# Self-attention's scaled values written in order, root estimates on GpSimd, and eight weight pieces moved to the last stage

## The chip, the core and the metric

The kernel runs on one core of a Trainium2 chip, as one program. The core has TensorE (PE, matrix products into PSUM), VectorE (DVE), ScalarE (ACT), GpSimd (POOL) and SyncE (SP, which only issues transfers and waits). The engines run side by side and wait for each other on semaphores. The metric is the time of one execution on the device in microseconds, as the median of several runs.

## The reference

A layer of a perceiver for 32 sequences of 32 queries of width 1024 (1024 rows in all), with a context of 257 rows of width 256 for each sequence. Cut to what matters:

```python
x = x + cross_attention(layernorm(x), ctx)        # 16 heads, latent width 256
# self-attention with quantized linears ("bitlinear")
h = layernorm(x)
def bitlinear(x, w, g):
    xn = x / sqrt(mean(x * x) + 1e-6) * g
    return int8_quant(xn) @ ternary_quant(w).T
q, k, v = (bitlinear(h, w, g) for each of wq, wk, wv)
x = x + bitlinear(softmax(q k^T / 8) v, wo, go)
# feed-forward with block-scaled operands: blocks of 32 along the last axis
h = layernorm(x)
x = x + mx(silu(mx(h) @ mxw(w_gate).T) * (mx(h) @ mxw(w_up).T)) @ mxw(w_down).T
```

`mx` and `mxw` scale a block of 32 by a power of two taken from its largest magnitude and round to a few bits; `mxw` is the coarser one for weights. So every weight of the feed-forward part has to be quantized in the kernel, and every norm needs 1 / sqrt of a value per row.

## The kernel before

The rows are worked on in 8 tiles (NT) of 128. The program is a sequence of blocks, each with one instruction stream per engine, and a block starts when all engines have ended the one before. In every stream the order is the order of the code. Waits are written out as `wait_ge` on a semaphore; a `Signal` is one of them with its unit and head start, and an `Order` is VectorE's own semaphore with which it waits for its earlier results.

Stage 1, `fold_and_query`: layer norm of x (lines 485 to 502, two tiles a round; ScalarE's Sqrt in line 554, VectorE's reciprocal and one Newton step in `inverse_root`, line 125), turned by TensorE; weights folded head by head (lines 621 to 640) and queries made (line 651). Beside it VectorE quantizes the weights of the down projection in 32 pieces of 128x1024 (`piece`, line 506, with `magnitudes`, `largest`, `block_scales`, `shift` and `rounded`), which SyncE loads and stores to `down_q`; between the pieces SyncE loads the next stage's inputs (`first.load`, line 444). ScalarE sums the magnitudes of the attention weights (line 597) and stores the queries (line 603). At the end VectorE sums what ScalarE has left (line 532) and TensorE and VectorE make the weights' means.

Stage 2, `cross_attention`, is not touched by the diff.

Stage 3, `cross_out`: per tile the output product (line 1362), the residual, a layer norm, its RMS norm (ScalarE's Square in line 1258), the multiplication by the root on VectorE (line 1341) and by the three gains on GpSimd (line 1224), and int8 rounding on VectorE (`to_int8`, lines 233 to 245). VectorE also makes four ternary weight tiles (`ternary`, line 1285) in each tile. TensorE turns the rounded values (line 1373) behind the next tile's product.

Stage 4, `self_attention`: a loop of `step(t, u, tiles)`, in which tile t is projected and scored, tile t - 1 gets its output (RMS root, gain, int8, product of line 1813, residual of line 1688) and tile t - 2 its layer norm and block scaling (`mx_units`, line 248, then `times_scale`, line 274, which multiplies fp8 units by their block's scale). `times_scale` walks the units in order and writes the transposed order that TensorE wants. The two Sqrt of ScalarE stand in lines 1529 and 1549, with Exp in line 1571. TensorE's keys' projection waits for the residual (`x2_ready`, line 1762).

Stage 5, `feed_forward`: 64 steps (8 column groups of 8 tiles). TensorE makes gate and up (line 2049) into one of four pairs of PSUM banks, ScalarE applies Silu (line 1962), VectorE multiplies and block-scales (lines 1996 to 2005), GpSimd multiplies with the scale (line 279, behind a small add in line 1939 that only holds its place), ScalarE copies into `mid` (line 1953). Then, as the last part, TensorE turns `mid` and multiplies with the 32 pieces of `down` (lines 2066 and 2077), which were loaded in four parts.

## Time and profile before

| what | value |
|---|---|
| time, median of 3 runs | 1824.75 us (1824.27 to 1824.98) |
| time of the profiled execution | 1828.86 us |
| its span, first to last instruction | 1826.8 us |
| TensorE matmul busy | 1447.9 us (79%) |
| VectorE busy | 1340.6 us (73%) |
| ScalarE busy | 697.1 us (38%) |
| GpSimd busy | 144.0 us (8%) |
| granted TensorE clock, mean | 0.884 of full speed |

The spans and waits all come from the one profiled execution, which is 4.1 us above the median. The stages lie at about 0 to 307, 307 to 861, 861 to 1123, 1123 to 1449 and 1449 to the end, the last with its final part from 1685 on. A row of the timeline gives an instruction or a run of equal ones with start and length; in square brackets stands how long the engine was idle before it and what ended that.

### The profile page before, as it was taken

How to read it: one execution, taken by the hardware profiler on the slowest of the kernel's cores; microseconds unless marked ns; L12 is line 12 of the kernel's file. 1: busy time of each engine (PE TensorE's matmuls, PEld its weight loads, DVE VectorE, ACT ScalarE, POOL GpSimd, SP SyncE). 2: the span in 40 equal slices, each digit the busy share in tenths (PEclk: the TensorE clock that was granted, in tenths of full speed). 3: DMA queues.
4: the chain of work that ended last, by engine and by line, in shares of the span. 5: the costliest groups of instructions: out<-in, count | busy, mean ns of one | idle time of the engine just before them, and what ended most of it. 6: DMA issues, size and time to landing. Idle time of an engine off the chain costs nothing. (4 is left out here: it accounts for less than half of the span.)

```text
span 1826.8 us, 25292 instructions
## 1 busy us (share of the span) xinstructions
PE 1447.9 (79%) x6792; PEld 874.1 (48%) x6792; DVE 1340.6 (73%) x2522; ACT 697.1 (38%) x1353; POOL 144.0 (8%) x167
## 2 busy tenths in 40 slices
PE   3999931677878877885999993877665299999999
PEld 3994411465665556563444441444344144444554
DVE  5888887899999999993388884457775578887111
ACT  3113421556666756762032332444344133333100
POOL 0000000000000000000113222000000033333000
PEclk9559975889998999897999996889887599999999
DMA  5889973553654465356354626000010254130111
GB/s 182 303 277 318 336 250 117 190 186 97 209 188 164 148 215 185 105 203 242 122 195 150 225 95 232 24 30 29 29 57 29 107 193 165 66 114 0 46 57 57
DMA packets 118420, 271.09 MB, mean 148 GB/s; under 512 B 11184, under 2 KB 40272, under 8 KB 115696
## 3 DMA queue, kind: packets, MB, share of 16 engines
q1 hardware_dynamic: 94192, 196.18, 31.1%
q10 hardware_dynamic: 24192, 74.46, 11.3%
q8 instruction: 19, 0.31, 0.1%
q14 instruction: 17, 0.14, 0.0%
HBM read 203.26 MB, written 60.85 MB: 145 GB/s over the span
## 5 line engine op out<-in xcount | busy, mean ns | idle before, releaser
L1362 PE MATMUL psum<-big,lat 128*128 128x512 f32 x512 | 223.7, 598 | 16.4 <-DMA lat<-latent_d 16.4
L2049 PE MATMUL psum<-gu,x 128*128 128x512 bf16 x1024 | 223.3, 382 | 12.2 <-DMA gu<-gate_up_q 9.9
L1074 PE MATMUL psum<-at_t,kr 128*128 128x512 f32 x256 | 137.8, 689 | 41.6 <-ACT at_t L959 41.6
L2049 PEld LDWEIGHTS psum<-gu,x 128*128 x1024 | 100.7, 98 | 134.6 <-issue 15.5
L1362 PEld LDWEIGHTS psum<-big,lat 128*128 128x128 f32 x512 | 97.8, 192 | 137.1 <-issue 137.1
L1055 PE MATMUL psum<-kr_t,qs 128*128 128x257 f32 x512 | 117.7, 382 | 9.2 <-ACT qs L919 5.0
L1739 PE MATMUL psum<-big,xq_t 128*128 128x512 bf16 x384 | 101.8, 426 | 27.2 <-DVE x L1688 21.6
L1224 POOL TENSOR_TENSOR xn<-hn,gains 128x1024 f32<-128x1024 f32 x24 | 59.2, 2496 | 745.5 <-DVE hn L1341 745.5
L651 PE MATMUL psum<-big 128*128 128x512 f32 x256 | 113.1, 605 | 0.8 <-ACT big L573 0.8
L2077 PE MATMUL psum<-down,mt 128*128 128x512 bf16 x512 | 111.1, 379 | 0.2
L1055 PEld LDWEIGHTS psum<-kr_t,qs 128*128 128x128 f32 x512 | 95.5, 190 | 33.0 <-issue 15.2
L1074 PEld LDWEIGHTS psum<-at_t,kr 128*128 128x128 f32 x256 | 53.2, 219 | 106.7 <-issue 102.2
L1953 ACT ACTIVATE mid<-mq 128x512 bf16 (+1 forms) x64 | 40.3, 630 | 143.5 <-POOL mq L279 143.5
L1086 PE MATMUL psum<-cx,kckv 128*128 128x128 f32 x512 | 67.0, 298 | 26.1 <-ACT cx L968 26.1
L2022 DVE TENSOR_TENSOR x<-psum,x 128x512 f32<-128x512 f32 x16 | 10.3, 686 | 103.4 <-PE psum L2077 103.4
L1086 PEld LDWEIGHTS psum<-cx,kckv 128*128 128x128 f32 x512 | 65.5, 213 | 32.6 <-issue 31.0
L651 PEld LDWEIGHTS psum<-big 128*128 128x128 f32 x256 | 49.7, 195 | 63.5 <-issue 62.5
L1739 PEld LDWEIGHTS psum<-big,xq_t 128*128 (+1 forms) x384 | 41.1, 108 | 79.8 <-issue 48.3
L2077 PEld LDWEIGHTS psum<-down,mt 128*128 128x128 bf16 x512 | 49.8, 98 | 60.2 <-ACT mt L1979 0.4
L939 ACT ACTIVATE at<-psum,nmax 128x257 f32<-128x257 f32 x128 | 59.2, 485 | 43.5 <-DVE nmax L897 43.5
L1034 PE MATMUL psum<-qg,wkr 64*128 64x128 f32 x576 | 54.3, 340 | 24.4 <-ACT qs L919 9.5
L1266 ACT ACTIVATE xq<-xn 128x1024 bf16<-128x1024 f32 x24 | 25.4, 1057 | 121.0 <-DVE xn L244 121.0
(185 smaller groups left out, 2734.9 us busy)
## 6 DMA issues: line engine op xcount, KB each, us to landing
w<-in_gate_up SPq DMA_DIRECT2D x18, 1024.0 KB, 5.6
w<-in_down SPq DMA_DIRECT2D x34, 512.0 KB, 5.2
rows<-in_bit_w ACTq DMA_DIRECT2D x32, 512.0 KB, 7.5
big<-in_gate_up SPq DMA_DIRECT2D x16, 1024.0 KB, 8.9
gate_up_q<-q SPq DMA_DIRECT2D x32, 512.0 KB, 3.4
raw<-in_bit_w ACTq DMA_DIRECT2D x32, 512.0 KB, 5.1
gu<-gate_up_q SPq DMA_DIRECT2D x16, 1024.0 KB, 6.4
kv<-in_ctx SPq DMA_DIRECT2D x36, 256.0 KB, 3.3
```

Of the source, the lines that this page charges most:

```text
L651: ins = pe.matmul(banks[4 + n % 4][:, :], fold[:, j, m * P:(m + 1) * P], hq_t[:, j, hf * 512:(hf + 1) * 512], start=j == 0, stop=j == DT - 1)
L939: act.activation(at[:, v, t, :], banks[t][:, 0:L], ACT.Exp, bias=nmax[:, v, t:t + 1], accum_out=esum[:, v, t:t + 1])\
L1034: ins = pe.matmul(banks[4 + h % 4][:, cc * P:(cc + 1) * P], wkr[rows, h // 2, cc * P:(cc + 1) * P], qg[rows, h // 2, :], start=True, stop= ...
L1055: ins = pe.matmul(banks[t][:, 0:L], qs[:, u, cc, t * P:(t + 1) * P], kr_t[:, u % 2, cc, :], start=cc == 0, stop=cc == CH - 1)
L1074: ins = pe.matmul(banks[6 + cc][:, :], kr[:, u, j, cc * P:(cc + 1) * P], at_t[:, j, :], start=j == 0, stop=j == NC - 1)
L1086: ins = pe.matmul(banks[4 + f % 2][:, s * P:(s + 1) * P], kckv[:, 4 * f + s, cc, :], cx[:, cc, 4 * f + s, :], start=cc == 0, stop=cc == CH ...
L1224: pool.tensor_tensor(out=xn[:, m, :], in0=hn[:, :], in1=gains[:, m, :], op=ALU.mult).then_inc(gained.sem, 1)
L1362: ins = pe.matmul(banks[2 * u + hf], lat[:, u, h, :], wo[:, h, hf * 512:(hf + 1) * 512], start=h == 0, stop=h == H - 1)
L1739: ins = pe.matmul(banks[hf], xq_t[:, m, c, bass.ds(t * P, P)], tern[:, m, c, half(hf)], start=c == 0, stop=c == DT - 1)
L1953: act.activation(mid[:, t, bass.ds(m * IC, IC)], mq[:, t % 2, :], ACT.Copy)\
L2049: ins = pe.matmul(banks[2 * s + half], x3[:, t, c, :], gu[:, v, half:2 * PPC:2, c * P:(c + 1) * P], start=c == 0, stop=c == JL - 1)
L2077: ins = pe.matmul(banks[4 + 2 * u + hf], mt[:, u, j, :], down[:, 16 * hf:16 * (hf + 1), j, :], start=j == 0, stop=j == BLK - 1)
```

## The change

It has five parts. (1) The first estimate of each inverse root is made by GpSimd as `ve ** -0.5`, in one `tensor_tensor` with the operation pow on a 128x1 column against a constant column; ScalarE's Sqrt and VectorE's reciprocal go, in stages 1, 3 and 4. (2) In stage 3 the three multiplications by root and gain are made by VectorE, each in one instruction, in place of one by the root on VectorE and three by the gains on GpSimd. (3) In stage 4 the scaled values are written in the order in which they lie in memory, and the fp8 units are read with a step instead. (4) Only 24 (`DNE`) of the down pieces are quantized in stage 1, and SyncE loads the next stage's inputs after correspondingly fewer of them. (5) The other eight are loaded raw in stage 5 and quantized by VectorE there, one in each eight steps after the fourth, right into `down`, in memory that `mt` uses later; the loop over the steps is written out. ScalarE, TensorE and SyncE wait for the last of them before the final part.

The diff, cut to its core:

```diff
-    dve.reciprocal(sd[:, 2:3], sd[:, 1:2]).then_inc(order.sem, order.one())
-    dve.wait_ge(order.sem, order.so_far())
+def first_root(pool, ve, power, sd):
+    return pool.tensor_tensor(out=sd[:, 2:3], in0=ve, in1=power, op=ALU.pow)
 # stage 1
-                cuts = [(DNP // 2 - 1) * k // 8 for k in (0, 4, 5, 6, 7, 8)]
+                cuts = [(DNE // 2 - 1) * k // 8 for k in (0, 4, 5, 6, 7, 8)]
-                with dve.Fori(0, DNP // 2) as i:
+                with dve.Fori(0, DNE // 2) as i:
+                with pool.Fori(0, NT // 2) as i:
+                    for u in range(2):
+                        pool.wait_ge(var_ready.sem, var_ready.at(2 * i + u + 1))
+                        first_root(pool, ve[:, u:u + 1], power[:, :], sd[:, u, :]).then_inc(sd_ready.sem, 1)
 # stage 3
-                        dve.tensor_scalar(out=hn[:, :], in0=hn[:, :], scalar1=sd[:, 1, 0:1],
-                                          scalar2=None, op0=ALU.mult).then_inc(rn_ready.sem, 1)
+                        for m in range(3):
+                            dve.wait_ge(xq_ready.sem, xq_ready.at(3 * t + m - 2))
+                            dve.scalar_tensor_tensor(out=xn[:, m, :], in0=hn[:, :], scalar=sd[:, 1, 0:1],
+                                                     in1=gains[:, m, :], op0=ALU.mult, op1=ALU.mult)\
+                                .then_inc(gained.sem, 1)
 # stage 4
-                        act.activation(sd[:, 0, 1:2], ve[:, 0:1], ACT.Sqrt).then_inc(rms_sd.sem, 1)
-                        act.activation(sd[:, 1, 1:2], ve[:, 1:2], ACT.Sqrt).then_inc(ln_sd.sem, 1)
+                        first_root(pool, ve[:, 0:1], power[:, :], sd[:, 0, :]).then_inc(rms_sd.sem, 1)
+                        first_root(pool, ve[:, 1:2], power[:, :], sd[:, 1, :]).then_inc(ln_sd.sem, 1)
-                        times_scale(dve, v8[:, :].rearrange("p (b g j) -> p b g j", g=4, j=JL),
-                                    bmax[:, :],
-                                    xq[:, u, :, :, :].rearrange("p j g b -> p b g j"))\
+                        dve.tensor_tensor(out=xq[:, u, :, :, :],
+                                          in0=v8[:, :].rearrange("p (b g j) -> p j g b", g=4, j=JL),
+                                          in1=bmax[:, :].unsqueeze(1).unsqueeze(1)
+                                          .to_broadcast([P, JL, 4, BLK]), op=ALU.mult)\
                             .then_inc(xq_ready.sem, 1)
 # stage 5
+                def load_raw(k):
+                    sp.dma_start(w[:, k % 2, :, :], a["down"][DNE + k]).then_inc(part_in[k % 2].sem, 16)
+                for k in range(2):
+                    load_raw(k)
+                    if m > 1:
+                        sp.wait_ge(w_rounded.sem, w_rounded.at(m - 1))
+                        load_raw(m)
-                        part = slice((m - 1) * DNP // 4, m * DNP // 4)
+                        part = slice((m - 1) * DNE // 4, m * DNE // 4)
+                sp.wait_ge(w_rounded.sem, w_rounded.at(DNP - DNE))
+                act.wait_ge(w_rounded.sem, w_rounded.at(DNP - DNE))
+                def piece(k, v):
+                    dve.wait_ge(part_in[v].sem, part_in[v].at(k // 2 + 1))
+                    magnitudes(dve, w[:, v, :, :], c).then_inc(order.sem, order.one())
+                    dve.wait_ge(order.sem, order.so_far())
+                    largest(dve, order, c, most, amax[:, :], order)
+                    dve.wait_ge(order.sem, order.so_far())
+                    block_scales(dve, order, amax[:, :], p2[:, :], low_e[:, :], top[:, :], low[:, :])
+                    shift(dve, order, w[:, v, :, :], c, over_first(low_e[:, :], BLK), w[:, v, :, :],
+                          order)
+                    dve.wait_ge(order.sem, order.so_far())
+                    rounded(dve, order, w[:, v, :, :], c, down[:, DNE + k, :, :],
+                            over_first(top[:, :], BLK), over_first(low[:, :], BLK), w_rounded)
+                    dve.wait_ge(w_rounded.sem, w_rounded.at(k + 1))
-                with dve.Fori(0, STEPS // 4) as k:
+                for k in range(STEPS // 8):
+                        if s == 3:
+                            piece(k, k % 2)
                 pe.wait_ge(down_in.sem, down_in.at(4))
+                pe.wait_ge(w_rounded.sem, w_rounded.at(DNP - DNE))
```

## Rows read from the trace of the kernel before

**Rows 1.** Windows by stage: length, busy of PE, PEld, DVE, ACT, POOL, clock, DMA share, GB/s.

```profile
0.00:307.50 307.50, 215.31 (x770) 150.19 (x770) 247.87 (x563) 75.22 (x140) 4.96 (x13) 0.75 0.76 261
...
861.00:1123.00 262.00, 235.49 (x704) 109.91 (x704) 192.27 (x365) 69.41 (x87) 59.22 (x24) 0.94 0.48 176
1123.00:1449.50 326.50, 216.92 (x1280) 128.55 (x1280) 203.60 (x362) 125.76 (x192) 3.51 (x1) 0.82 0.11 40
...
1477.50:1684.70 207.20, 205.99 (x977) 94.46 (x975) 175.18 (x421) 70.11 (x119) 71.44 (x120) 1.00 0.28 96
```

**Rows 2.** The timeline at the end of stage 1: start, length, engine, line.

```profile
244.88 0.69 DVE L175 TENSOR_SCALAR c<-w 128x1024 uint16<-128x1024 uint16 x1
...
249.56 0.35 ACTq L603 DMA_DIRECT2D queries_d<-qr  x1
249.84 1.04 ACT L597 ACTIVATE rows<-rows 128x1024 f32<-128x1024 f32 x1
...
304.33 0.18 DVE L532 TENSOR_REDUCE wsums<-wabs 128x4 f32<-128x32 f32 x1
307.64 0.10 POOL L812 MEMSET kr_t<- 128x4 f32 x1 [91.14 <-POOLq L400]
```

**Rows 3.** TensorE in stage 4, timeline of two tiles, one after the other.

```profile
1279.50 3.61 PE L1813 MATMUL psum<-big,oq_t 128*128 128x512 bf16 x16 [2.24 <-ACT oq_t L1566]
...
1315.96 5.30 PE L1813 MATMUL psum<-big,oq_t 128*128 128x512 bf16 x16 [2.24 <-ACT oq_t L1566]
...
1327.45 4.94 PE L1739 MATMUL psum<-big,xq_t 128*128 128x512 bf16 x16 [4.11 <-DVE x L1688]
```

**Rows 4.** VectorE in stage 4, timeline of the later of these tiles.

```profile
1318.03 4.64 DVE L279 TENSOR_TENSOR xq<-v,bmax 128x1024 bf16<-128x1024 fp8e4 x1
...
1325.74 1.41 DVE L1688 SCALAR_TENSOR_TENSOR x<-psum,ostep,x 128x512 f32<-128x512 f32 x2
```

**Rows 5.** The groups by line and shape; busy us, mean ns.

```profile
L1224 POOL TENSOR_TENSOR xn<-hn,gains 128x1024 f32<-128x1024 f32 x24 | 59.2, 2496 | 745.5 <-DVE hn L1341 745.5
L1634 DVE SCALAR_TENSOR_TENSOR o<-o,sd,go 128x1024 f32<-128x1024 f32 x8 | 10.3, 1284 | 0.3
L264 DVE TENSOR_TENSOR hn<-hn,binv 128x1024 f32<-128x1024 f32 x8 | 9.8, 1225 | 0.3
L128 DVE RECIPROCAL sd<-sd 128x1 f32<-128x1 f32 x40 | 6.5, 162 | 27.1 <-ACT sd L1529 17.7 <-ACT sd L1253 7.2 <-ACT sd L1549 2.2
L1939 POOL TENSOR_TENSOR spare<-identb 128x1 f32<-128x1 bf16 x64 | 12.4, 193 | 483.1 <-DVE v L270 483.1
```

**Rows 6.** The landing time of the query stores of line 603.

```profile
DMA to landing us min/median/max: 3.4/9.6/11.8
```

**Rows 7.** The timeline of VectorE at the start of stage 5.

```profile
1470.84 0.69 DVE L1996 TENSOR_TENSOR silu<-silu,psum 128x512 f32<-128x512 f32 x1 [0.30 <-PE psum L2049]
...
1474.30 0.68 DVE L1996 TENSOR_TENSOR silu<-silu,psum 128x512 f32<-128x512 f32 x1
```

**Rows 8.** Waits in stage 5: who for whom, us in total, times, longest.

```profile
DVE silu L1996 <- PE psum L2049: 19.2, 62, 2.7
```

**Rows 9.** The timeline of TensorE, transposes of stage 3 and of the last part.

```profile
1092.29 1.50 PE L1373 MATMUL psum<-identb,xq 128*128 128x128 bf16 x24
...
1681.29 2.19 PE L2066 MATMUL psum<-identb,mid 128*128 128x128 bf16 x32
```

**Rows 10.** The timeline of VectorE in stage 3, its last tile.

```profile
1094.51 0.68 DVE L1313 TENSOR_TENSOR x<-psum,x 128x512 f32<-128x512 f32 x1
...
1104.21 0.75 DVE L1341 TENSOR_SCALAR hn<-hn,sd 128x1024 f32<-128x1024 f32 x1
1107.42 1.22 DVE L233 TENSOR_REDUCE amax<-xn 128x1 f32<-128x1024 f32 x1 [2.45 <-POOL xn L1224]
...
1110.27 2.71 DVE L244 TENSOR_SCALAR xn<-xn 128x1024 f32<-128x1024 f32 x1
...
1115.32 0.69 DVE L244 TENSOR_SCALAR xn<-xn 128x1024 f32<-128x1024 f32 x1
```

More of the change, by code:

```diff
@@ L215, in shift @@
     dve.scalar_tensor_tensor(out=shifted, in0=c, scalar=W_SHIFT, in1=w, op0=ALU.mult, op1=ALU.add)\
-        .then_inc(ready.sem, 1)
+        .then_inc(ready.sem, ready.one() if ready is order else 1)
 def rounded(dve, order, shifted, c, q, top, low, ready):
@@ L297, in perceiver_layer @@
         wmean = sb(early, "wmean", [P, 8])
+        power = sb(early, "power", [P, 1])
         queries_d = dram("queries_d", [P, H // 2, N])
@@ L316, in perceiver_layer @@
             first = CrossInputs(nc, es, cross, sb)
-            fold_and_query(nc, es, a, sb, banks, ident, identb, wabs, wmean, queries_d, end_d, down_q,
+            fold_and_query(nc, es, a, sb, banks, ident, identb, wabs, wmean, power, queries_d, end_d, down_q,
                            big, first)
@@ L444, in _ @@
                         first.load(sp, a, part)
-                load(DNP // 2 - 1, 1)
+                load(DNE // 2 - 1, 1)
                 for u in range(2):
-                    store(DNP // 2 - 1, u)
+                    store(DNE // 2 - 1, u)
                 sp.wait_ge(end_made.sem, END_ROPED)
@@ L483, in _ @@
                 var_ready.open(dve)
-                per = 2 * 8
+                per = 2 * 7
                 with dve.Fori(0, NT // 2) as i:
@@ L529, in _ @@
                     order.counted(per)
-                order.start(base + DNP // 2 * per)
+                order.start(base + DNE // 2 * per)
                 dve.wait_ge(abs_done.sem, abs_done.at(4 * DT))
@@ L1128, in _, with cross_out @@
                 make_latents(pe, TURNS - 1)
-def cross_out(nc, es, a, sb, banks, identb, wmean, latent_d, x1_d, ternary_d, xq_t, xs,
+def cross_out(nc, es, a, sb, banks, identb, wmean, power, latent_d, x1_d, ternary_d, xq_t, xs,
               wo, wo_in, tern_in):
@@ L1165, in cross_out @@
         hn_ready, ms_ready = sig("hn_ready"), sig("ms_ready", ahead=1)
-        rn_ready, gained = sig("rn_ready"), sig("gained", ahead=3)
+        gained = sig("gained")
         xn_ready = sig("xn_ready")
@@ L1216, in _ @@
             def _(pool):
-                gained.open(pool)
-                pool.wait_ge(fixed_in.sem, fixed_in.at(1))
                 with pool.Fori(0, NT) as t:
-                    for m in range(3):
-                        pool.wait_ge(xq_ready.sem, xq_ready.at(3 * t + m - 2))
-                        pool.wait_ge(rn_ready.sem, rn_ready.at(t + 1))
-                        pool.tensor_tensor(out=xn[:, m, :], in0=hn[:, :], in1=gains[:, m, :],
-                                           op=ALU.mult).then_inc(gained.sem, 1)
+                    for k in range(2):
+                        pool.wait_ge(ve_ready.sem, ve_ready.at(2 * t + k + 1))
+                        first_root(pool, ve[:, k:k + 1], power[:, :], sd[:, k, :]).then_inc(sd_ready.sem, 1)
             @block.scalar
@@ L1386, in _, with self_attention @@
                 turn(NT - 1)
-def self_attention(nc, es, a, sb, psum, banks, ident, identb, wmean, x1_d, x2_d, x3_d, ternary_d,
+def self_attention(nc, es, a, sb, psum, banks, ident, identb, wmean, power, x1_d, x2_d, x3_d, ternary_d,
                    xq_t, xs, big, tern_in):
@@ L1500, in _, with roots @@
                 pool.memset(diag[:, :, :, :], 0.0).then_inc(diag_zero.sem, 1)
+                def roots(t, last, before):
+                    if last:
+                        pool.wait_ge(rms_ve.sem, rms_ve.at(t))
+                        first_root(pool, ve[:, 0:1], power[:, :], sd[:, 0, :]).then_inc(rms_sd.sem, 1)
+                    if before:
+                        pool.wait_ge(ln_ve.sem, ln_ve.at(t - 1))
+                        first_root(pool, ve[:, 1:2], power[:, :], sd[:, 1, :]).then_inc(ln_sd.sem, 1)
+                roots(1, True, False)
+                with pool.Fori(2, NT + 1) as t:
+                    roots(t, True, True)
+                roots(NT + 1, False, True)
             @block.scalar
@@ L1872, in feed_forward @@
         done = sig("done", ahead=2)
-        x2_in = [sig(f"x2_in{u}", 16) for u in range(2)]
+        part_in = [sig(f"part_in{u}", 16) for u in range(2)]
         res_ready = sig("res_ready", ahead=2)
         res_stored = [sig(f"res_stored{u}", 16, 1) for u in range(2)]
+        w_rounded = sig("w_rounded")
+        RAW = (DNP - DNE) // 2
         dve_order = es.enter_context(nc.semaphore("p5_dve_order"))
@@ L1901, in _ @@
                     .then_inc(x3_in[1].sem, 16)
+                def load_raw(k):
+                    sp.dma_start(w[:, k % 2, :, :], a["down"][DNE + k]).then_inc(part_in[k % 2].sem, 16)
+                for k in range(2):
+                    load_raw(k)
                 for m in range(1, NIC):
@@ L1988, in _ @@
                     sg.open(dve)
-                per = 4 * 5
-                with dve.Fori(0, STEPS // 4) as k:
+                def piece(k, v):
[11 more added lines that the diff above has]
+                    dve.wait_ge(w_rounded.sem, w_rounded.at(k + 1))
+                per = 8 * 5 + 1 + 5 + 4 + 2 + 2
+                for k in range(STEPS // 8):
                     order.start(k * per)
-                    for s in range(4):
-                        n = 4 * k + s
+                    for s in range(8):
+                        n = 8 * k + s
                         dve.wait_ge(silu_done.sem, silu_done.at(n + 1))
@@ L2005, in _ @@
                             .then_inc(v8_ready.sem, 1)
+                        if s == 3:
+                            piece(k, k % 2)
+                    order.counted(per)
+                order.start(STEPS // 8 * per)
                 with dve.Fori(0, NT // 2) as i:
@@ L2024, in _ @@
                             if hf == 0:
-                                ins.then_inc(dve_order, 1)
+                                ins.then_inc(order.sem, order.one())
                         ins.then_inc(res_ready.sem, 1)
```

61 lines of the change are left out of this document (30 added, 31 removed).

## The prediction

> **What bounds the kernel now.** I read the windows by stage first. The five stages run one after the other, so each has its own bound and the page's share of 79% for TensorE says nothing about a single one. In stage 1 (fold and query) TensorE is busy 215 of 307.5 us; in stage 4 (self-attention) 217 of 326.5 us with VectorE busy 204, so neither is full there; in stage 5's steady part TensorE is busy 206 of 207 us at full clock, and VectorE 175 [rows 1]. In stage 3 (cross output) TensorE is busy 235 of 262 us [rows 1].
>
> Then the timeline where stage 1 ends. The reader is to see that ScalarE's last absolute values start at 249.84 and the last query store is issued at 249.56, while VectorE goes on rounding down pieces until 304.33; from 244.88, the start of the 25th piece, to there are exactly eight, (304.33 - 244.88) / 8 = 7.43 us each [rows 2]. For more than 50 us nothing but VectorE works.
>
> Stage 4 is a loop of waits: VectorE root, scaled output, int8, layer norm, block scaling, residual, then TensorE's next projection, which waits for the residual (4.11 us idle) [rows 3]. What VectorE spends from root to residual is paid in every tile. The write of the scaled values (line 279) takes 4.64 us for 1024 elements [rows 4], where the multiply of line 264 of the same count takes 1.225 us [rows 5].
>
> **The change part by part.**
>
> *Eight pieces leave stage 1.* VectorE is then done near 244.9 and no longer last. Late next are the last absolute values (from 249.84) and the last query store (issued at 249.56) [rows 2]. In the stage's opening eight reciprocals, 8 x 0.2 us (0.162 [rows 5] and a semaphore step), lie on the chain from one x tile to the next, and the power in their place runs beside the other tile's statistics: -1.6 us for all that follows. The store is then issued at 248.0; 0.35 us of issue, a landing between 3.4 and 9.6 us [rows 6] (I take 4, near the least, since little else is left to move then) and 0.5 for the end of the block give 252.8 as the start of stage 2, in place of 307.64 [rows 2]. **-54.8 us** (-49.2 with the long landing). The next stage's inputs are loaded after fewer pieces, so 1.25 MB more crosses the DMA engines before 246 us; VectorE has some 4 us of cover for that. SyncE's end-row store moves along with its queue.
>
> *The pieces arrive in stage 5.* The steady part holds 60 steps: 207.2 / 60 = 3.453 us a step for TensorE, 175.18 / 60 = 2.92 us of VectorE's busy time [rows 1]; with 0.15 us of gaps between its dependent instructions that is 3.07 us. The second step of [rows 7] starts with no idle time before it, so VectorE can run ahead of TensorE's pace when its product is there. VectorE waited for TensorE 19.2 us in 62 steps [rows 8]. Eight steps and a piece are 8 x 3.07 + 7.5 = 32.1 us, where TensorE needs 27.6: VectorE becomes the bound from the first piece on. Sixty steps then take 60 x 3.07 + 8 x 7.5 = 244 us in place of 207: +37, and 1 us for two raw loads that share the opening. **+38 us**. By the waits it is the same: 60 us of pieces less the 19.2 us that are no longer waited, 41. Bounds: +31 if pieces overlap more than in stage 1; +47 if a step stays at 3.17 us and GpSimd's scaling holds up each piece's start by 0.5 us. What queues behind a piece is the product of the next gate and up; TensorE can be four steps ahead (eight banks) and then stops some 4 us. If its clock falls in that stop, the same 4 us cover it. ScalarE and TensorE wait for the last piece before the last stage; it comes four steps ahead of the end, and costs nothing.
>
> *Roots.* All 40 reciprocals go (0.162 us each), with the waits before them: 17.7 us for the RMS roots in stage 4, 2.2 us for the layer-norm roots there, 7.2 us in stage 3 [rows 5]. In the 17.7 lies ScalarE's table load, behind the copies of the keys. Table loads all go: Square and Copy already run on Exp's table. In place comes one power on GpSimd, which the trace does not show. Lower bound: GpSimd's add of the same 128x1 shape, 0.193 us, with 0.12 us of hand-over; upper bound: its multiply of 1024 elements, 2.5 us [rows 5]. I take 0.6 us from ve to first estimate, nearest to the add, as one element is worked on. Stage 4, tiles 2 to 8 of the RMS roots (the first waits for TensorE anyway): 15.4 + 7 x 0.2 - 7 x 0.6 = 12.6 us gained. Layer norm: 2.2 + 8 x 0.2 - 8 x 0.6 = 1.0 us lost.
>
> *Scaled values in order.* The write becomes contiguous and the fp8 read steps 32 bytes. Bounds: 1.225 us, as line 264, and 4.64 us, as now. What decides: TensorE's transposes of line 2066 read with a step of 64 bytes at 2.19 / 32 = 0.068 us for 128 elements, those of line 1373 read in order at 1.50 / 24 = 0.063 [rows 9]. SBUF gives strided reads at 1.9 elements per ns there, and VectorE wants 1024 / 1225 ns = 0.84. So I take 1.23: 8 x 3.4 = 27.3 us gained, all on the chain. TensorE's last product, which the residual needs, ends at 1321.26 while VectorE is still in line 279 until 1322.67 and gets to the residual at 1325.74 [rows 3, 4]; 5.2 us earlier is about the time at which that product can be done too, as its inputs come 1 us sooner without the table load. It just does not bind.
>
> By the Trainium skill, Advanced Engine Details and Errata, section SBUF Cachelines, accesses that each fall on another 16-byte line pay a penalty, which speaks against a read with a step of 32 bytes. The transposes above show almost none for reads; with it, the first rival below holds.
>
> Shorter idle spells may also keep TensorE's clock up. Its granted mean in stage 4 is 0.82 of 2.4 GHz [rows 1], so for part of it the 1.2 GHz level holds: the same 16 matmuls take 3.61 us or 5.30 and 4.94 us after idle stretches [rows 3], up to 1.7 us in each of two places of a tile. I count 5 us over six tiles (0 to 12). Stage 4: 12.6 - 1.0 + 27.3 + 5 = **-43.9 us**.
>
> *Stage 3.* The three gains move to VectorE: 3 x 1.284 = 3.9 us [rows 5] for 3.2 us (1104.21 to 1107.42). But lines 241 and 244 are stretched while GpSimd multiplies, 2.71 against 0.69 us and 0.4 more [rows 10]: 5.65 us become 3.95. VectorE has then 2.3 us less in a tile, which TensorE's products hide but in the last one, whose sums start at 1094.51 [rows 10], 2.1 us after TensorE has left its product (transposes from 1092.29 [rows 9]). -2.1 - 1.7 - 0.1 = **-3.9 us**.
>
> **Sum.** -54.8 + 38 - 43.9 - 3.9 = -64.6 us on a span of 1826.8, 1762.2. The profiled execution took 1828.86, the median is 1824.75; less 64.6 that is 1760 us. Own range of this case 1746 to 1777.
>
> **Rivals.**
>
> *The strided read costs as much as the strided write.* Against it the transposes of [rows 9], for it the 4.64 us [rows 4], whose cause the trace does not separate. 27.3 us are not gained: 1788 us.
>
> *The power is slow software, 1.6 to 2.6 us.* For it: GpSimd takes twice VectorE's time for a multiply, 2.50 against 1.225 us [rows 5], and no power is in the trace. 15 roots in stage 4 and some 3 elsewhere, 18 x 1.5 us more: 1787 us.
>
> *The power is slower still, and the kernel is slower than before.* Place: each wait of VectorE for a first estimate. From 3.7 us a root it decides, that is 3.1 more than I take: 15 x 3.1 in stage 4, some 5 in stage 3's last tile, and some 3 in each of four rounds of stage 1's opening make up the 64.6. At 5 us it is 15 x 4.4 + 8 + 4 x 5.4, and stage 3's other seven tiles go over TensorE's cover by 4 each: 1760 + 124 = 1884 us. Nothing in the profile excludes it but the add of 0.193 us.
>
> *The pieces are hidden better or worse.* 1747 if all VectorE's idle time can be filled, 1776 with the held-up pieces; both within the range.
>
> *The change does not do what it says*: the table loads stay. Excluded, as Exp's table serves the squares before the root's load in every tile of stage 4.
>
> **How the numbers follow.** Forecast 0.66; strided read 0.11; slow power 0.15; pieces or clock far off 0.03; slower than before 0.05. The range goes from 1744 to 1794, which takes in the first two rivals. Under 0.2% (3.6 us) a measurement can't tell from no change. Faster 0.94, the same 0.01, slower 0.05.
>
> **What would show it.** Stage 2 starts near 253; line 279 on VectorE at 1.2 us; GpSimd's powers at 0.2 to 0.5 us; no table load in stages 3 and 4; VectorE without a wait for TensorE in stage 5 and TensorE stopping 4 us in each eight steps; stage 4 some 44 us and stage 3 4 us shorter. I am wrong if a power takes microseconds, if strided reads are slow, or if stage 1 ends on a DMA.

## The result, and the profile after

The changed kernel takes 1771.5 us (median of four executions, 1763.0 to 1778.2) against 1824.5 (1822.9 to 1825.0): a ratio of 0.971, interval 0.966 to 0.976. The forecast was 1760, its range 1744 to 1794. So the time lies in the range, and the sum was 11.5 us too good (6 us by 1766.3, the median of all fourteen executions that the changed kernel had in the end). Two things need an account: where the sum is off, and why the changed kernel spreads over 15 us where the first four executions of the kernel before spread over 2.

The windows of the changed kernel by stage come first (the columns of [rows 1]; this execution took 1776.8 us, its span is 1775.0):

```profile
0.00:255.90 255.90, 222.99 (x770) 158.71 (x770) 191.88 (x435) 72.54 (x132) 9.00 (x23) 0.77 0.82 289
255.90:809.00 553.10, 417.41 (x2246) 313.89 (x2247) 488.83 (x752) 332.90 (x788) 0.08 (x1) 0.89 0.51 173
809.00:1066.50 257.50, 235.23 (x704) 109.68 (x704) 193.45 (x365) 57.30 (x64) 15.16 (x16) 0.95 0.49 179
1066.50:1354.40 287.90, 205.97 (x1280) 125.32 (x1280) 179.68 (x346) 103.70 (x160) 12.30 (x17) 0.87 0.13 46
1354.40:1632.80 278.40, 237.53 (x1056) 107.01 (x1056) 244.41 (x569) 72.44 (x128) 78.20 (x126) 0.93 0.31 110
1632.80:1775.00 142.20, 134.37 (x736) 72.65 (x736) 20.97 (x33) 16.51 (x17) 1.19 (x2) 0.97 0.15 52
```

The same cuts in the kernel before give 307.6, 553.7, 261.8, 326.5, 235.0 and 142.2 us. Against the forecast's terms:

| part | forecast, us | measured, us |
|---|---|---|
| stage 1 | -54.8 | -51.7 |
| stage 2, not touched | 0 | -0.6 |
| stage 3 | -3.9 | -4.3 |
| stage 4 | -43.9 | -38.6 |
| stage 5 up to the last part | +38 | +43.4 |
| last part | 0 | 0 |
| sum | -64.6 | -51.8 |

**End of stage 1**, timeline, the answer to [rows 2]:

```profile
240.86 0.69 DVE L231 TENSOR_TENSOR q<-q,low 128x1024 bf16<-128x1024 bf16 x1
241.98 0.43 SPq L454 DMA_DIRECT2D end_d<-end_kr  x1
249.34 0.60 ACT L598 ACTIVATE qr<-psum 128x512 f32<-128x512 f32 x1 [5.62 <-PE psum L658]
250.00 0.35 ACTq L610 DMA_DIRECT2D queries_d<-qr  x1
253.10 1.04 ACT L604 ACTIVATE rows<-rows 128x1024 f32<-128x1024 f32 x1
254.26 0.19 DVE L543 TENSOR_REDUCE wsums<-wabs 128x4 f32<-128x32 f32 x1 [12.71 <-ACT rows L604]
255.87 0.11 POOL L819 MEMSET kr_t<- 128x4 f32 x1 [97.92 <-POOLq L405]
```

VectorE's last piece ends at 241.55 and it then waits 12.71 us. What is late now is TensorE's last product: ScalarE copies it at 249.34, takes the last four absolute values behind that copy, VectorE and TensorE make the weights' means of them (VectorE's last operation ends at 255.51), and stage 2 starts at 255.87, 6.5 us after the copy began.

**Groups by line** of the changed kernel, the answer to [rows 5, 10]:

```profile
L1670 DVE TENSOR_TENSOR xq<-v,bmax 128x1024 bf16<-128x1024 fp8e4 x8 | 16.0, 2000 | 0.3
L1342 DVE SCALAR_TENSOR_TENSOR xn<-hn,sd,gains 128x1024 f32<-128x1024 f32 x24 | 29.4, 1280 | 1.0
L248 DVE TENSOR_SCALAR xn<-xn 128x1024 f32<-128x1024 f32 x24 | 16.7, 694 | 0.8
L129 DVE SCALAR_TENSOR_TENSOR sd<-sd,ve 128x1 f32<-128x1 f32 x40 | 8.8, 219 | 16.1 <-POOL sd L142 15.9
L142 POOL TENSOR_TENSOR sd<-ve,power 128x1 f32<-128x1 f32 x40 | 28.4, 709 | 1070.1 <-DVE ve L1319 748.1 <-DVE ve L1637 204.9 <-DVE ve L1654 58.5
```

The scaled values (line 1670, before it line 279) take 2.00 us: neither the 4.64 of before nor the 1.23 that the forecast took. In stage 3 the gain costs 1.28 us on VectorE and line 248 (before it line 244) is 0.69 us in all 24 places, no longer 1.37 in the mean.

**Stage 4**, timeline of one tile, from the layer norm's variance to the next projection, the answer to [rows 3, 4]:

```profile
1204.60 0.15 DVE L1654 TENSOR_SCALAR ve<-mv 128x1 f32<-128x1 f32 x1
1204.83 0.55 POOL L142 TENSOR_TENSOR sd<-ve,power 128x1 f32<-128x1 f32 x1 [6.82 <-DVE ve L1654]
1205.41 0.22 DVE L129 SCALAR_TENSOR_TENSOR sd<-sd,ve 128x1 f32<-128x1 f32 x1 [0.66 <-POOL sd L142]
...
1209.05 5.30 PE L1823 MATMUL psum<-big,oq_t 128*128 128x512 bf16 x16 [1.89 <-ACT oq_t L1575]
...
1210.67 2.00 DVE L1670 TENSOR_TENSOR xq<-v,bmax 128x1024 bf16<-128x1024 fp8e4 x1
...
1215.74 1.41 DVE L1698 SCALAR_TENSOR_TENSOR x<-psum,ostep,x 128x512 f32<-128x512 f32 x2
...
1217.41 3.62 PE L1749 MATMUL psum<-big,xq_t 128*128 128x512 bf16 x16 [2.62 <-DVE x L1698]
```

A power takes 0.55 us in this stage (0.71 in the mean of all 40) and VectorE waits 0.66 us from the variance to the first Newton operation; the forecast took 0.6. One step of each tile is still the residual (line 1698) that TensorE waits for. From the first residual to the seventh it is 184.8 us for six tiles, 30.8 each, against 36.0 before (1181.55 to 1397.48).

**Stage 5**, timeline of the first piece. Line 179 opens it, line 231 ends it; the next step begins with line 2044:

```profile
1381.97 0.69 DVE L179 TENSOR_SCALAR shared<-shared 128x1024 uint16<-128x1024 uint16 x1
1382.14 0.57 POOL L1970 TENSOR_TENSOR spare<-identb 128x1 f32<-128x1 bf16 x1 [2.19 <-DVE v L274]
1382.66 1.04 POOL L283 TENSOR_TENSOR mq<-v,bmax 128x512 bf16<-128x512 fp8e4 x1
1382.69 2.11 DVE L189 TENSOR_TENSOR shared<-shared 128x512 bf16<-128x512 bf16 x4
...
1389.58 0.69 DVE L231 TENSOR_TENSOR down<-down,low 128x1024 bf16<-128x1024 bf16 x1
1390.31 0.69 DVE L2044 TENSOR_TENSOR silu<-silu,psum 128x512 f32<-128x512 f32 x1
```

A piece takes 8.34 us (1381.97 to 1390.31), not 7.5; the plain steps behind it start every 3.07 us, as forecast. The four maxima of line 189, each over half of what the one before left, take 2.11 us. By shapes:

```profile
L189 DVE TENSOR_TENSOR shared<-shared 128x512 bf16<-128x512 bf16 x8 | 10.4, 1294 | 0.3
L189 DVE TENSOR_TENSOR shared<-shared 128x256 bf16<-128x256 bf16 x8 | 2.3, 292 | 0.3
```

(these two are from the execution of the run after_again, below). The first maximum takes 1.29 us; in stage 1 the same shape takes 0.43.

The waits of stage 5, the answer to [rows 8]:

```profile
PE psum L2101 <- DVE silu L2044: 21.8, 6, 5.1
DVE silu L2044 <- PE psum L2101: 19.8, 4, 16.1
```

TensorE now stops for VectorE, six times, 3.6 us in the mean and 5.1 us at the longest. VectorE's four waits for TensorE are all in the opening (16.1 us is the first product); after the fourth step it never waits.

### The profile page after: what moved, and what is told of

Read it like the earlier page. It is cut to its first block and busy times, and to the rows that moved or that the text cites. A ratio compares the mean times of both kernels' runs of the same rounds, so it can differ in the third digit from the quotient of the medians.

```text
span 1775.0 us, 24574 instructions
## 1 busy us (share of the span) xinstructions
PE 1453.5 (82%) x6792; PEld 887.3 (50%) x6792; DVE 1319.2 (74%) x2498; ACT 655.4 (37%) x1289; POOL 115.9 (7%) x184
## 3 DMA queue, kind: packets, MB, share of 16 engines
q10 hardware_dynamic: 24192, 74.46, 11.4%
## 5 line engine op out<-in xcount | busy, mean ns | idle before, releaser
L2101 PE MATMUL psum<-gu,x 128*128 128x512 bf16 x1024 | 233.2, 392 | 34.2 <-DVE silu L2044 21.8
L2101 PEld LDWEIGHTS psum<-gu,x 128*128 x1024 | 102.9, 101 | 164.2 <-issue 51.8
L1081 PE MATMUL psum<-at_t,kr 128*128 128x512 f32 x256 | 129.1, 651 | 42.1 <-ACT at_t L966 42.1
L1749 PE MATMUL psum<-big,xq_t 128*128 128x512 bf16 x384 | 96.2, 408 | 26.6 <-DVE x L1698 20.9
L2130 PE MATMUL psum<-down,shared 128*128 128x512 bf16 x512 | 111.1, 379 | 0.2
L1062 PEld LDWEIGHTS psum<-kr_t,qs 128*128 128x128 f32 x512 | 95.5, 190 | 30.2 <-issue 12.8
L142 POOL TENSOR_TENSOR sd<-ve,power 128x1 f32<-128x1 f32 x40 | 28.4, 709 | 1070.1 <-DVE ve L1319 748.1
L1093 PE MATMUL psum<-cx,kckv 128*128 128x128 f32 x512 | 72.9, 314 | 26.7 <-ACT cx L975 26.7
L1093 PEld LDWEIGHTS psum<-cx,kckv 128*128 128x128 f32 x512 | 71.4, 229 | 33.3 <-issue 31.7
L2130 PEld LDWEIGHTS psum<-down,shared 128*128 128x128 bf16 x512 | 49.8, 98 | 60.1 <-ACT shared L2011 0.4
L946 ACT ACTIVATE at<-psum,nmax 128x257 f32<-128x257 f32 x128 | 59.3, 485 | 43.9 <-DVE nmax L904 43.9
L1041 PEld LDWEIGHTS psum<-qg,wkr 64*128 64x128 f32 x576 | 52.2, 246 | 36.8 <-issue 18.5
```

The costliest lines, as they stand in the source:

```text
L946: act.activation(at[:, v, t, :], banks[t][:, 0:L], ACT.Exp, bias=nmax[:, v, t:t + 1], accum_out=esum[:, v, t:t + 1])\
L1041: ins = pe.matmul(banks[4 + h % 4][:, cc * P:(cc + 1) * P], wkr[rows, h // 2, cc * P:(cc + 1) * P], qg[rows, h // 2, :], start=True, stop= ...
L1062: ins = pe.matmul(banks[t][:, 0:L], qs[:, u, cc, t * P:(t + 1) * P], kr_t[:, u % 2, cc, :], start=cc == 0, stop=cc == CH - 1)
L1081: ins = pe.matmul(banks[6 + cc][:, :], kr[:, u, j, cc * P:(cc + 1) * P], at_t[:, j, :], start=j == 0, stop=j == NC - 1)
L1093: ins = pe.matmul(banks[4 + f % 2][:, s * P:(s + 1) * P], kckv[:, 4 * f + s, cc, :], cx[:, cc, 4 * f + s, :], start=cc == 0, stop=cc == CH ...
L1749: ins = pe.matmul(banks[hf], xq_t[:, m, c, bass.ds(t * P, P)], tern[:, m, c, half(hf)], start=c == 0, stop=c == DT - 1)
```

## The experiments

Every kernel was timed beside the kernel before on the same chip. The stages of the profiled executions, by the same cuts:

| run | median, us | 1 | 2 | 3 | 4 | 5 | last |
|---|---|---|---|---|---|---|---|
| changed, first | 1771.5 | 255.9 | 553.1 | 257.5 | 287.9 | 278.4 | 142.2 |
| after_again | 1763.9 | 238.3 | 555.5 | 257.4 | 287.8 | 279.0 | 142.3 |
| after_third | 1766.9 | 244.6 | 554.0 | 257.2 | 287.8 | 278.8 | 142.2 |
| lighter_pieces | 1761.2 | 238.4 | 554.1 | 257.4 | 287.7 | 279.4 | 143.2 |
| pieces_back | 1778.5 | 299.0 | 554.9 | 257.4 | 287.7 | 235.4 | 143.1 |
| six_pieces | 1768.5 | 265.6 | 555.8 | 257.3 | 287.8 | 264.0 | 142.8 |
| piece_later | 1758.7 | 244.0 | 553.1 | 257.5 | 287.8 | 272.1 | 142.3 |
| piece_later_again | 1758.0 | 242.5 | 558.2 | 257.8 | 288.2 | 272.2 | 142.3 |
| write_back | 1788.3 | 239.0 | 555.2 | 257.3 | 312.2 | 279.3 | 143.1 |
| roots_back | 1783.5 | 242.2 | 554.5 | 258.0 | 302.9 | 279.1 | 142.8 |
| power_twice | 1779.8 | 256.3 | 553.1 | 257.5 | 294.0 | 278.6 | 142.3 |
| read_in_order | 1755.1 | 241.4 | 553.7 | 257.2 | 285.5 | 280.5 | 142.8 |
| before_write_order | 1797.5 | 306.7 | 556.3 | 262.2 | 299.9 | 235.4 | 142.1 |

Each row of stages is one execution. The reader is to see that stages 3, 4 and the last repeat within 1 us wherever the code is the same, stage 5 within some 2, stage 2 within some 5, while stage 1 of one and the same code takes 238 to 256 us. That is why each edit is read from its own stage, and medians only beside it.

### Where the spread is: the changed kernel again

> The changed kernel as it is, run again. Its four executions so far took 1763.0, 1766.2, 1776.8 and 1778.2 us, with mean granted clocks of 0.902, 0.901, 0.893 and 0.892, where the kernel before stays within 2 us. Theory: the spread is TensorE's clock, most of it in stage 1, where the profiled execution (1776.8) has the fold at the lower level from about 28 us on, the kernel before only from about 55 us. Then a profile of an execution near 1765 shows the upper level in the fold for longer, and stage 2 starting some 3 to 5 us earlier than 255.87. Rival: the spread lies in stages 2 to 4, and stage 2 starts at 255 to 256 in each.

1763.9 us (1762.1 to 1767.8); the kernel before, seven times beside it, took 1818.7 to 1830.7, so it too spreads by more than its first four executions showed. Windows of TensorE alone, first the fold of the weights (40 to 136 us) and then the query, the changed kernel first (length, busy, granted clock, DMA share, GB/s):

```profile
40.00:136.00 96.00, 96.00 (x452) 0.50 0.84 291
136.00:240.00 104.00, 103.21 (x236) 0.97 0.96 341
```

and this run:

```profile
40.00:136.00 96.00, 92.60 (x487) 0.71 0.93 330
136.00:240.00 104.00, 94.95 (x222) 0.98 0.93 338
```

In the first execution TensorE is busy for all 96 us and is granted 0.50 of 2.4 GHz, the 1.2 GHz level, throughout. Here it gets the upper level between about 41 and 68 us and is through with the fold sooner: the first product of the query (line 658) starts at 117.9 in place of 136.9, stage 2 at 238.3 in place of 255.9. The spans differ by 14.7 us (1775.0 and 1760.3): stage 1 has 17.6 of them, stage 2 gives 2.4 back, and no other stage has more than 0.6. The theory named the right place, and the size is more than three times the 3 to 5 us that it expected.

> The changed kernel once more, as a base for the next run on the same chip and for the spread. Theory: its executions lie between 1762 and 1779, with stage 2's start between 238 and 256 by TensorE's clock in the fold, and stages 2 to 6 within 3 us of those seen (553 to 556, 257, 288, 278 to 279, 142).

1766.9 us (1759.3 to 1771.7), stage 2 at 244.6 with 0.62 of the clock from 40 to 136: between the other two, as the mean clock is. One execution came out below the 1762 us that were expected.

The other kept traces whose stage 1 has the same code say the same. ScalarE's copy of TensorE's last product begins at 249.3 and 249.7 us where the granted clock from 40 to 136 was 0.50 (the first execution, power_twice), at 238.1 and 237.5 where it was 0.62 (after_third, piece_later), and at 230.4 to 231.4 where it was 0.71 to 0.73 (after_again, piece_later_again, read_in_order, write_back). So TensorE's end in stage 1 moves by 19 us with the clock of the fold.

### Who ends stage 1

> In stage 1 each of the 24 pieces leaves out one operation of 0.69 us (the upper clamp of the rounded weights, so its output is cheaper and not the reference's), 24 x 0.73 = 17.5 us of VectorE's work. It asks who ends stage 1 in the changed kernel. Theory: TensorE's fold and query at their granted clock, then ScalarE's last absolute values; the end stays where TensorE's last product puts it, 6 to 9 us behind it (238 with a spell of some 30 us at the upper level in the fold, 256 without one), and the kernel gains at most 2 us. Rival: VectorE's pieces end it, as in the executions near 1764, where their last operation ends 0.7 us ahead of the last absolute values; then stage 2 would start at 230 or sooner and the kernel would gain 5 us or more.

```diff
-    dve.tensor_tensor(out=q, in0=q, in1=top, op=ALU.min).then_inc(order.sem, order.one())
-    dve.wait_ge(order.sem, order.so_far())
+    if both:
+        dve.tensor_tensor(out=q, in0=q, in1=top, op=ALU.min).then_inc(order.sem, order.one())
+        dve.wait_ge(order.sem, order.so_far())
...
-                            over_first(top[:, u, :], BLK), over_first(low[:, u, :], BLK), q_ready)
+                            over_first(top[:, u, :], BLK), over_first(low[:, u, :], BLK), q_ready, both=False)
```

1761.2 us (1758.0 to 1769.5), beside 1766.9 (1759.3 to 1771.7) of the changed kernel on the same chip: 5.7 us by the medians, more than the 2 us of the theory, though most of the executions overlap. Timeline of this kernel:

```profile
228.50 0.69 DVE L232 TENSOR_TENSOR q<-q,low 128x1024 bf16<-128x1024 bf16 x1
...
231.94 0.60 ACT L599 ACTIVATE qr<-psum 128x512 f32<-128x512 f32 x1 [5.72 <-PE psum L659]
...
236.86 0.19 DVE L544 TENSOR_REDUCE wsums<-wabs 128x4 f32<-128x32 f32 x1 [7.67 <-ACT rows L605]
...
238.37 0.10 POOL L820 MEMSET kr_t<- 128x4 f32 x1 [82.84 <-POOLq L406]
```

The pieces end at 229.2, and stage 2 does not start sooner for it (238.4; after_again, with as good a clock, 238.3). It starts 6.4 us after the copy of TensorE's last product began, as in the changed kernel's first execution (6.5), and in power_twice, after_third and piece_later too (6.5 each). In these the stage is TensorE's, at the clock it is granted. But with a better clock TensorE is not the last. Timeline of piece_later_again, whose stage 1 is the changed kernel's:

```profile
231.32 0.60 ACT L600 ACTIVATE qr<-psum 128x512 f32<-128x512 f32 x1 [5.71 <-PE psum L660]
238.57 0.69 DVE L231 TENSOR_TENSOR q<-q,low 128x1024 bf16<-128x1024 bf16 x1
239.68 0.43 SPq L456 DMA_DIRECT2D end_d<-end_kr  x1
242.46 0.10 POOL L821 MEMSET kr_t<- 128x4 f32 x1 [83.30 <-POOLq L407]
```

Here VectorE's last piece ends 7.9 us after the copy began, the end row's store, which stands behind that piece's store on SyncE, is issued at 239.68, and stage 2 starts 2.8 us later, 11.1 us after the copy began. In read_in_order and roots_back it starts 2.7 us after the issue of that store. In after_again and write_back the two ends nearly meet: 3.3 and 3.0 us after the issue, 7.9 and 7.8 after the copy. So with 24 whole pieces and the fold's clock at 0.71 or better the pieces and their stores end the stage, by up to 4.6 us over TensorE's path, and the rival holds in part: this is where lighter pieces can gain.

### The pieces: none, six, eight

> All 32 pieces are rounded in stage 1 again; the rest of the change stays. Theory: stage 1 ends about 2 us ahead of where the kernel before ends it (307.64), so some 50 us later than in the changed kernel, and stage 5 falls by 43.4 us to 235.0; in all 6 to 8 us slower than the changed kernel, so the move of the pieces is worth that little. Rival: the shorter stage 5 with TensorE at full pace costs clock elsewhere, or stage 1 gains nothing from its opening; then 10 us or more.

`DNE = 32`, no raw loads or pieces in stage 5. 1778.5 us (1776.8 to 1779.5). Stage 5 falls to 235.4, as expected. Stage 1 is 299.0 us, 8.6 less than in the kernel before, not 2: VectorE does 32 pieces there with 13.6 us of waits for their stores against 19.2, and starts 3.7 us sooner (46.0 against 49.7). Against the changed kernel the medians are 7 to 15 us apart, by which of its medians one takes. Moving the pieces costs 43 us in stage 5 and saves 43 to 61 in stage 1: it is worth between nothing and 17 us, by which execution of the changed kernel one sets beside it, and 12 by the median of all fourteen (1766.3).

> Six pieces in stage 5 in place of eight, 26 in stage 1. In the changed kernel VectorE's last piece in stage 1 ends at 241.55 and it waits until 254.26 for the last absolute values, so 12.7 us of two pieces' 14.9 are free. Theory: stage 1 ends 2 us later, stage 5 is 2 x 8.33 = 16.7 us shorter as VectorE is still its bound: 14 us faster than the changed kernel, near 1757. Rival: TensorE's pace binds where no piece is left, and stage 5 gains 10 us or less.

`DNE = 26`; stage 5 as expected, 264.0 us. But stage 1 is 265.6. The waits of VectorE from 45 us to its end in this run:

```profile
DVE q L226 <- DMA down_q<-q: 24.1, 8, 7.2
```

Of 26 pieces the last ends at 262.56. In the changed kernel 24 pieces ended at 241.55 with 17.1 us of such waits; two more should have come to 256.4, and the stores held up VectorE 7 us longer. 1768.5 us (1766.7 to 1776.9): no gain over eight. The 12.7 us of idle VectorE that this run meant to use are not there in every execution: after_third has 12.0 and power_twice 14.0, but piece_later 4.9, after_again 0.7, and piece_later_again and read_in_order none.

### The first maximum of a piece in stage 5

> In stage 5 each piece begins after the product and the first reduction of the next step, some 1.4 us later, when GpSimd has done the scaling of the step before. In the changed kernel the first maximum of a piece (line 189, 128x512) takes a mean of 1.296 us there, against 0.43 in stage 1, and a whole piece 8.33 us. Theory: it is held up by GpSimd's scaling (1.05 us), which starts 0.03 us before it. Then it falls to 0.43 us, a piece to 7.45 us, and stage 5 is 8 x 0.86 = 6.9 us shorter. Rival: it is the place of the buffers in SBUF, or the transfers of that stage; then it stays at 1.3 us and stage 5 at 278.4 us.

```diff
+    if between is not None:
+        between()
     dve.tensor_scalar(out=amax.bitcast(U32), in0=amax.bitcast(U32), scalar1=EXPONENT,
...
-                                 v8[:, s % 2, :].rearrange("p (b j) -> p b j", j=BLK))\
+                                 v8[:, s % 2, :].rearrange("p (b j) -> p b j", j=BLK),
+                                 (lambda: piece(k, k % 2)) if s == 4 else None)\
                             .then_inc(v8_ready.sem, 1)
-                        if s == 3:
-                            piece(k, k % 2)
```

1758.7 us (1756.5 to 1761.8). Timeline:

```profile
1370.57 1.04 POOL L285 TENSOR_TENSOR mq<-v,bmax 128x512 bf16<-128x512 fp8e4 x1
...
1372.15 0.69 DVE L179 TENSOR_SCALAR shared<-shared 128x1024 uint16<-128x1024 uint16 x1
...
1372.88 1.24 DVE L189 TENSOR_TENSOR shared<-shared 128x512 bf16<-128x512 bf16 x4
```

and by shape:

```profile
L189 DVE TENSOR_TENSOR shared<-shared 128x512 bf16<-128x512 bf16 x8 | 3.4, 426 | 0.3
```

The same buffers, the same shape, 0.43 us when GpSimd's scaling is over, and stage 5 is 6.9 us shorter than in after_again. The cause is shown: the two engines hold each other up. The changed kernel's rows show it both ways. GpSimd's one-element add of line 1970, 0.19 us elsewhere, takes 0.57 while VectorE's line 179 runs (until 1382.66); then GpSimd's scaling has its turn and VectorE's first maximum is held up by it. By the Trainium skill, SBUF — State Buffer, section SBUF: two separate sides, VectorE and GpSimd share a pair of ports as an exclusive lock, taken by whichever starts first, and an operation of VectorE with two inputs in SBUF needs it against a GpSimd operation that reads SBUF. The rows agree: the scaling starts 0.03 us before the maximum, and the maximum takes 0.87 us longer (1.29 against 0.43), most of the 1.04 us of the scaling.

> Pieces of stage 5 begun after the next step's first reduction, again, beside the changed kernel on the same chip. Theory: stage 5 at 272 us against 279, so 7 us faster than the changed kernel once both have the same clock in the fold; the medians differ by 5 to 9 us. Rival: the spread of stage 1 (up to 17 us) hides it in the medians.

1758.0 us (1753.6 to 1771.7) beside 1766.9 (1759.3 to 1771.7) of the changed kernel on the same chip, 9 us by the medians and 6.6 by stage 5. The fastest form that computes the reference; against the kernel before its ratio is 0.964, interval 0.961 to 0.967.

### Scaled values

> Only the scaled values of self-attention go back to the write out of order. The operation takes 4.64 us in place of 2.00. Theory: all of it is on the chain, 8 x 2.64 = 21.1 us more in stage 4 and up to 3 us more through the clock, 309 to 312 us for the stage in place of 287.9. Rival: TensorE's product for the residual or the sums it waits for would bind by then, and only 10 to 15 us come.

The call `times_scale(dve, v8..., bmax..., xq[...].rearrange("p j g b -> p b g j"))` is back. 1788.3 us (1787.9 to 1799.0). Groups:

```profile
L283 DVE TENSOR_TENSOR xq<-v,bmax 128x1024 bf16<-128x1024 fp8e4 x8 | 37.1, 4642 | 0.3
```

Stage 4 takes 312.2 us, 24.4 more than in after_again: 21.1 are the operation (8 x 2.64), and the 3.3 left over come with a lower clock (0.83 in the stage against 0.87). Nothing hides it.

> The kernel before with only the scaled values written in order. Theory: 4.64 to 2.00 us in eight tiles on the chain, 21.1 us, and up to 3.3 through the clock, as in the changed kernel when that part alone was undone (24.4): about 1801 us, stage 4 at 302 to 306 us. Rival: with ScalarE's table load still in the chain, the sums and TensorE's product for the residual end later and hide part; then 10 to 15 us, 1810 to 1815.

```diff
-    times_scale(dve, v8[:, :].rearrange("p (b g j) -> p b g j", g=4, j=JL), bmax[:, :],
-                xq[:, u, :, :, :].rearrange("p j g b -> p b g j"))
+    dve.tensor_tensor(out=xq[:, u, :, :, :],
+                      in0=v8[:, :].rearrange("p (b g j) -> p j g b", g=4, j=JL),
+                      in1=bmax[:, :].unsqueeze(1).unsqueeze(1).to_broadcast([P, JL, 4, BLK]), op=ALU.mult)
```

1797.5 us (1793.7 to 1804.8) against 1826.8; stage 4 from 326.5 to 299.9. This one edit is worth 26.6 us of the stage, half of what the whole change brings. It is 2 us more than the theory's upper end, and no run says where they come from.

> The scaled values are read in the order of memory as well as written in it (so they come in another order than they should: the kernel leaves the reordering out). Theory: the operation falls from 2.00 us to 1.23, as line 268 of the same count, so the read with a step of 32 bytes costs 0.77 us, and stage 4 is 8 x 0.77 = 6.2 us shorter. Rival: the fp8 input or the broadcast of four dimensions costs it, and it stays at 2.0 us.

In `in0` the order becomes `"p (j g b) -> p j g b"`: the kernel leaves the reordering out, so its values come in the wrong places. 1755.1 us (1752.8 to 1762.9). The operation takes 1.22 us, so the read with a step of 32 bytes costs 0.78: the read theory held. By the Trainium skill, Advanced Engine Details and Errata, section SBUF Cachelines, a read that falls on another 16-byte line each time pays; the two durations agree. But stage 4 is only 2.3 us shorter, not 6.2. Timeline of this run, the projection behind the residual:

```profile
1232.25 5.31 PE L1749 MATMUL psum<-big,xq_t 128*128 128x512 bf16 x16 [3.52 <-DVE x L1698]
```

Its residuals come every 30.57 us, and this product, 3.62 us at the upper clock in the changed kernel's tile above, takes 5.3 in all six tiles. In after_again it takes 3.62 in two tiles and 5.1 to 5.3 in four; there the residuals come 29.8 to 29.9 us apart twice and 31.1 to 31.4 four times, 30.8 in the mean. Over six tiles VectorE saves 6 x 0.78 = 4.7 us and two products cost 1.7 us more each, which leaves 1.3; measured are 1.3 (183.4 us against 184.7). Why these products meet the lower level more often here stays open: the clock of the stage as a whole hardly differs (0.86 against 0.87).

### Roots

> The first estimates of all roots go back to ScalarE's square roots, with VectorE's reciprocals; the rest of the change stays. Theory, from the rows: stage 4, 7 RMS roots x 1.86 us (from ve to the first Newton operation 2.68 in the kernel before, 0.82 after) less 8 layer-norm roots x 0.2, so 11.4 us more, 299 us in place of 287.9, and up to 4 more through the clock; stage 1 two to three us later in its opening, but with TensorE's clock up for longer, stage 2 starting between 253 and 257; stage 3 two to three us more. In all some 14 us. Rival: the table loads fall into gaps that the shorter chain has, and stage 4 grows by less than 6 us.

```diff
-            first_root(pool, ve[:, u:u + 1], power[:, :], sd[:, u, :]).then_inc(sd_ready.sem, 1)
+            act.activation(sd[:, u, 1:2], ve[:, u:u + 1], ACT.Sqrt).then_inc(sd_ready.sem, 1)
...
+    dve.reciprocal(sd[:, 2:3], sd[:, 1:2]).then_inc(order.sem, order.one())
+    dve.wait_ge(order.sem, order.so_far())
```

The same in stages 3 and 4. 1783.5 us (1781.3 to 1785.6). Stage 4 is 302.9, 15.1 us more: 11.4 of the chain, as worked out in the theory, and 3.7 left over, with a lower clock (0.83 against 0.87). Stage 3 is only 0.6 longer. VectorE waits there 18.1 us for roots, but TensorE's products cover it, as they cover its other work in seven of eight tiles. The fold begins at 42.9 in place of 40.2.

> Each power in self-attention is issued twice, one after the other (the first into a column that nobody reads). One takes 0.55 us there. Theory: each of 15 roots on the chain costs 0.55 us more, stage 4 is 8.3 us longer (296.2), in all 8 us slower. Rival: GpSimd's issue and hand-over make up most of the 0.82 us from ve to the Newton step and overlap, so that the second adds less than 0.3 us each, under 4.5 us.

```diff
+                        pool.tensor_tensor(out=sd[:, 0, 1:2], in0=ve[:, 0:1], in1=power[:, :], op=ALU.pow)
                         first_root(pool, ve[:, 0:1], power[:, :], sd[:, 0, :]).then_inc(rms_sd.sem, 1)
```

and the same ahead of the layer norm's. 1779.8 us (1771.4 to 1784.1). VectorE's waits for the power in stage 4 rise from 10.6 to 18.9 us, 0.55 each as the theory says; the stage is 6.2 us longer, so 2 of the 8.3 don't show in the time. This prices a root: its 0.55 us of GpSimd stand in VectorE's wait in full, and three quarters of them in the time. With the write back or the roots back the stage lost more than the chain did, here less; the clock of the stage is 0.85. Around this cycle length 1 us of chain is worth between 0.4 and 1.3 us of time.

## Why the prediction was right or wrong

**What is late after the pieces leave stage 1.** It named the last absolute values and the last query store, and added up the store. Where TensorE is the last, it is the absolute values: the means made of them end 0.4 us ahead of stage 2 (255.51 and 255.87), and as much in the four other traces of this kind. The time was the larger fault: it took TensorE's end from the one trace of before, which had 0.55 of the clock in the fold. There the copy of the last product began at 246.08; in before_write_order, whose stage 1 is the same, it began at 239.19, and stage 2 at 306.7 in place of 307.6. Where VectorE ended the stage that number was free to vary and the time did not show it; once it is the bound it is the time. In the execution that was profiled stage 2 came 3.1 us later than forecast (255.9 for 252.8), in after_again 14.5 sooner. And where the clock is good, the stage ends on the end-row store behind VectorE's last piece. The prediction had called a stage 1 that ends on a DMA a sign of being wrong; in those executions it does.

**The opening.** Taken as 1.6 us, it is 3.2: TensorE's fold begins at 40.44 in place of 43.68. By roots_back 2.7 of it are the roots.

**Pieces in stage 5: the mis-sized term.** VectorE as the bound from the first piece and steps of 3.07 us came as forecast, TensorE's stops of some 4 us nearly (six in place of eight, up to 5.1). The piece was taken at 7.5 us and takes 8.34. The working named GpSimd's scaling at a piece's start, and gave it 0.5 us as an outer bound; piece_later shows 0.86 us, and it is paid each time, 8 x 0.86 = 6.9. The place could be read from the trace of before: the scaling of a step starts 0.2 to 0.3 us after VectorE's last operation of it, so a piece put there always meets it; the price could not. The 1 us for two raw loads was not needed: VectorE's first product starts 11.3 us into the stage, 11.8 before.

**Scaled values: mis-sized too.** Forecast 1.23 us, measured 2.00, 8 x 0.77 = 6.2 us of gain that did not come. The step that failed is the inference from TensorE's transposes that SBUF gives VectorE's strided read at full speed [rows 9]. The first rival had the direction right and the price wrong: a quarter of the way to the write's cost, not all. The other half of the reasoning, that all of it is on the chain, held for the 2.64 us between write and read (write_back) and not for the last 0.78: without them stage 4 is 2.3 us shorter, not 6.2 (read_in_order). So even a read at full speed would have left the stage some 3 us short of the forecast.

**Roots.** 0.6 us taken, 0.66 measured; both rivals on a slow power fell, though the power takes 0.55 us, a little over the 0.2 to 0.5 that the prediction named. Table loads are gone from stages 3 and 4. RMS roots: 2.68 us from the variance to the first Newton operation before, 0.82 now, 7 x 1.86 = 13.0 (forecast 12.6). Layer norm lost 8 x 0.2 = 1.6 (forecast 1.0).

**Clock in stage 4.** Forecast 5 us; 38.6 less 21.1, 13.0 and -1.6 leaves 6.1. It is what is left over and was not measured by itself; the granted clock of the stage rose from 0.82 to 0.87.

**Stage 3** came within 0.4 us.

**The sum.** Stage 1 missed by 3.1 us, stage 4 by 5.3 and stage 5 by 5.4, and stages 2 and 3 came out 1.0 better: these are the 12.8 by which the profiled execution missed. The terms behind them are TensorE's end, the strided read (6.2 by its duration, against 1.1 more from the clock than forecast) and the hold-up of the pieces (6.7, less the 1 for the loads). The range held the time because it had been drawn to the rivals, and not because the uncertainty that decided between 1763 and 1778, the fold's clock, was in it. That was luck.

## What to carry to other kernels

When work leaves an engine that ends a stage, what comes next is an engine whose time the trace shows once, with whatever clock it had: look at its granted clock, and give the stage the width between its two levels. The engine that was relieved may be the last again in the better executions, as VectorE was here. A small operation on VectorE with two inputs in SBUF, placed just behind the hand-over to GpSimd, paid 0.87 us for GpSimd's 1.04 us operation; one product and one reduction between them made it free. Where this permutation had to be paid on one side, the read (fp8, a step of 32 bytes) was the cheaper: 2.00 us against 4.64 for the write (bf16, a step of 256 bytes) of 1024 elements, and 1.22 with both in order.

## What the runs showed of the hardware that was not expected

TensorE was busy 96 of 96 us in the fold and still had 1.2 GHz all that time in two of the kept executions (the first and power_twice); in others of the same code the upper level held for some 17 us (after_third) or 27 (after_again) of it. It is worth up to 17.6 us of stage 1, and the fourteen executions of the changed kernel spread from 1759.3 to 1778.2. What decides it was not found: TensorE's fold begins between 40.2 and 40.9 us in these four, and roots_back, with the slower opening (42.9), had the upper level for a while too.

The waits for the stores of the rounded pieces add up to between 7 and 24 us over stage 1 between runs of nearly the same loads (after_third 7.1, after_again 10.4, changed 17.1, lighter_pieces 22.7, six_pieces 24.1), at 0.84 to 0.93 of the DMA engines busy from 40 to 136 us; in the one profile of six_pieces this took back what keeping two pieces in stage 1 was to gain. What sets these waits was not found.
